# Fourth layer of a graph network: products with queries and channel sums taken for two pairs of edge tiles at once, values stored next to keys

**Trace summary.** How to read it: one execution, slowest core, us unless ns; L and a number is a source line. 1 busy time by engine, 2 the same in 40 slices (tenths; PEclk the granted TensorE clock), 3 DMA queues, 4 the chain that set the end, 5 groups by cost and what they waited for, 6 DMA issues and landing times. The chain is left out here.

```text
span 3924.3 us, 55865 instructions
## 1 busy us (share of the span) xinstructions
PE 2895.4 (74%) x12421; PEld 1992.5 (51%) x12421; DVE 2728.5 (70%) x6440; ACT 1937.4 (49%) x5841; POOL 2505.9 (64%) x2336
## 2 busy tenths in 40 slices
PE   5676764677777946777757688888887788888883
PEld 4454443444444634545533466666663466666662
DVE  4556567555553545666666599999996599999997
ACT  3544544111111332333334477877774377777775
POOL 4777773677775017777731788777761688777770
PEclk7767776889998977777778899999998899999996
DMA  4765554777777214444432799999983699999992
GB/s 150 162 161 144 159 159 102 215 233 231 230 226 202 68 57 130 133 131 133 134 74 94 193 222 220 212 219 213 211 186 120 177 223 219 219 210 216 216 206 83
DMA packets 364137, 676.12 MB, mean 172 GB/s; under 512 B 65281, under 2 KB 167665, under 8 KB 363826
## 3 DMA queue, kind: packets, MB, share of 16 engines
q0 software_dynamic: 162048, 406.78, 46.6%
q1 hardware_dynamic: 197666, 261.96, 20.5%
q10 hardware_dynamic: 4112, 3.83, 0.3%
HBM read 582.61 MB, written 89.74 MB: 171 GB/s over the span
## 5 line engine op out<-in xcount | busy, mean ns | idle before, releaser
L1779 POOL DMA_INDIRECT t_kv<-kv_tab,srcT x440 | 699.7, 1590 | 221.9 <-issue 116.7
L1981 PE MATMUL bank<-t_kv,t_oh 128*128 128x260 f32 x1760 | 529.3, 414 | 143.3 <-DVE acc L1849 95.7
L1340 POOL DMA_INDIRECT grow<-h_tab,srcT x440 | 417.0, 948 | 197.4 <-issue 96.9
L493 POOL DMA_INDIRECT grow<-h_tab,srcT x440 | 429.3, 976 | 164.5 <-issue 99.6
L1775 POOL DMA_INDIRECT t_kv<-kv_tab,srcT x440 | 440.0, 1000 | 134.1 <-issue 129.6
L808 POOL DMA_INDIRECT grow<-x_tab,srcT x440 | 416.0, 946 | 153.5 <-issue 92.7
L1951 PE MATMUL bank<-we,t_aT 128*128 128x256 f32 x1760 | 448.3, 401 | 22.1 <-DMA t_aT<-attrT_tab 21.2
L1934 ACT ACTIVATE t_kv<-t_kv 128x64 f32<-128x64 f32 x1760 | 461.7, 333 | 0.0
L1981 PEld LDWEIGHTS bank<-t_kv,t_oh 128*128 128x128 f32 x1760 | 291.5, 196 | 257.5 <-issue 118.3
L943 PE MATMUL bank<-grow,oh 128*128 128x272 f32 x880 | 299.1, 448 | 137.3 <-DMA grow<-x_tab,srcT 84.0
L1951 PEld LDWEIGHTS bank<-we,t_aT 128*128 128x128 f32 x1760 | 353.5, 204 | 78.2 <-DMA t_aT<-attrT_tab 22.8
(11 more groups left out here) (385 smaller groups left out, 5138.4 us busy)
## 6 DMA issues: line engine op xcount, KB each, us to landing
t_aT<-attrT_tab SPq DMA_DIRECT2D x110, 512.0 KB, 6.2
H<-in_edge_attr SPq DMA_DIRECT2D x440, 64.0 KB
attrT_tab<-H SPq DMA_DIRECT2D x55, 512.0 KB
t_ohT<-place_tab SPq DMA_DIRECT2D x110, 256.0 KB
H<-lo_tab SPq DMA_DIRECT2D x55, 256.0 KB
grow<-h_tab,srcT POOLq DMA_INDIRECT x880, 2.8
place_tab<-H SPq DMA_DIRECT2D x55, 256.0 KB, 2.9
wbig<-place_tab SPq DMA_DIRECT2D x55, 256.0 KB
```

Of the source, the lines that this page charges most:

```text
L493: nc.gpsimd.indirect_dma_start(out=grow[:, t % RA, :], out_offset=None, in_=h_tab, in_offset=bass.IndirectOffsetOnAxis(ap=srcT[:, t:t + 1] ...
L1340: nc.gpsimd.indirect_dma_start(out=grow[:, t % R2, :], out_offset=None, in_=h2_tab, in_offset=bass.IndirectOffsetOnAxis(ap=srcT[:, t:t + 1 ...
L1779: nc.gpsimd.indirect_dma_start(out=kv[:, u, :], out_offset=None, in_=kv_tab, in_offset=row, compute_op=ALU.add).then_inc(g_ready[u], 16)
L1981: nc.tensor.matmul(PS[4 + t % WIN3][:, 0:LHW], oh[:, t % OHS, :], kv[:, t % UB, F:KVW], start=True, stop=True).then_inc(products, 1)
```

**Timings so far.**

| what | before |
|---|---|
| time, median of 3 runs | 3932.28 us (3927.58 to 3939.14) |
| profiled execution, its own time | 3926.11 us |
| span of its core, mean granted TensorE clock | 3924.3 us, 0.865 |
| busy: PE, DVE, ACT, POOL | 2895.4, 2728.5, 1937.4, 2505.9 us |
| products with queries (L1813), one for each pair, in 2500 to 2700 us | 58, mean 681 ns |
| channel sums (L1819) in the same 200 us | 58, mean 683 ns |
| gathers of GpSimd, adding (L1779) and plain (L1775), 440 each | mean 1590 and 1000 ns |
| first and last product with queries | 2201.5 and 3849.7 us |

**Task.**

```python
q, k, v = (x @ Wq + bq), (x @ Wk + bk), (x @ Wv + bv)      # [n, 4, 64] each
e = (edge_attr @ We + be).reshape(-1, H, C)
k_j = k[src] + e
alpha = einsum('ehc,ehc->eh', q[dst], k_j) / sqrt(C)
ex = exp(alpha - segment_max(alpha, dst)[dst])
denom = segment_sum(ex, dst)
msg = (v[src] + e) * (ex / (denom[dst] + EPS))[..., None]
out = segment_sum(msg, dst).reshape(n, H * C) + x @ Ws + bs
# h = relu(conv(x, layer 1 weights)); out = conv(h, layer 2 weights); then x = layernorm(x + out)
```

**Modification.** The pairs of tiles are taken two at a time for the product with the queries and for the channel sum: one instruction of 1,024 columns stands for two of 512, done at the even step (product) and at the odd step (sum). The queries of two pairs lie in one PSUM tensor over two banks, and TensorE makes them together at the end of an odd step; there is one such buffer, where there were two of half the size. A row of `kv` is now keys, values, and then the four weights, where each head's weight stood behind its 64 value channels; so edge terms go onto keys and values by one instruction with a broadcast operand, on VectorE and on ScalarE. Even pairs are filled 7 pairs ahead and not 5, and the factor of the running sums is read one step later. The rescaling of the sums becomes two instructions. The tables of keys and values and the division by the sums follow the new order of the row.

```diff
@@ -126,7 +126,8 @@
         small = sb("small", [P, 3, 16, GRP])
         we = sb("we", [ED, F])
 
-        PS = [ctx.enter_context(nc.psum_tensor(f"bank{i}", [P, 512], F32)) for i in range(8)]
+        banks = [ctx.enter_context(nc.psum_tensor(f"bank{i}", [P, 1024], F32)) for i in range(4)]
+        PS = [banks[i // 2][:, i % 2 * 512:(i % 2 + 1) * 512] for i in range(8)]
 
         accf = acc[:, :, :].rearrange("p a b -> p (a b)")
...
@@ -1210,7 +1211,7 @@
         def softmax_at(p):
 
             b, k = (p // 8 - 1, p % 8) if p < PAIRS else (NBT - 1, p - PAIRS)
-            return (b, k) if b >= 0 and k < 3 else None
+            return (b, k) if b >= 0 and k < 4 else None
 
         class RunningSoftmax:
...
@@ -1727,7 +1727,7 @@
                         sp.wait_ge(x_out, NG * 16)
 
         UB = 40
-        AHEAD = 5
+        AHEAD = 7
         DVE_HEADS = 2
         OHS = 10
         WIN3 = 3
@@ -1742,23 +1742,22 @@
 
         def edge_order():
 
-            order = [p for p in range(AHEAD + 1) if not plain(p)]
-            for p in range(ET // 2):
-                order += [n for n in (p + AHEAD + 1,) if n < ET // 2 and not plain(n)]
-                order += [n for n in (p + 1,) if n < ET // 2 and plain(n)]
+            order = [p for p in range(AHEAD + 1) if not plain(p)] + [1]
+            for p in range(0, PAIRS, 2):
+                order += [n for n in (p + AHEAD + 1, p + 3) if n < PAIRS]
             return order, {p: j for j, p in enumerate(order)}
 
         def attend(layer):
             tag = f"t{layer}"
...
@@ -1798,32 +1797,30 @@
                             dve.wait_ge(e_ready, place[p] + 1)
                             for v in range(2):
                                 dve.wait_ge(g_ready[s + v], gathered(2 * p + v, UB))
-                            nc.vector.tensor_tensor(kv[:, s:s + 2, 0:F], kv[:, s:s + 2, 0:F], e, ALU.add).then_inc(k_added, 1)
-                            part = u_rows[:, s:s + 2, :, 0:C3]
-                            nc.vector.tensor_tensor(part, part, e.rearrange("p v (h c) -> p v h c", h=H3), ALU.add).then_inc(v_added, 1)
-                            dve.wait_ge(k_added, plains(p) + 1)
-
-                        def times_q(p):
-                            s = 2 * p % UB
-                            dve.wait_ge(q_ready, p + 1)
-                            for v in range(2):
-                                dve.wait_ge(g_ready[s + v], gathered(2 * p + v, UB))
-                            if p >= 2:
-                                dve.wait_ge(sums_done, p - 1)
-                            nc.vector.tensor_tensor(ks[:, p % 2, :, :], kv[:, s:s + 2, 0:F], PS[2 + p % 2][:, :].rearrange("p (v f) -> p v f", v=2), ALU.mult
-                                                    ).then_inc(q_used, 1)
-
-                        def sum_channels(p):
-                            b, i = 2 * p // NB, 2 * p % NB
-                            dve.wait_ge(q_used, p + 1)
-                            nc.vector.tensor_reduce(sm.al[:, b % 2, :, i:i + 2].rearrange("p h v -> p v h"), ks[:, p % 2, :, :].rearrange("p v (h c) -> p v h c", h=H3),
+                            part = kv[:, s:s + 2, 0:2 * F].rearrange("p v (a f) -> p v a f", a=2)
+                            nc.vector.tensor_tensor(part, part, e.unsqueeze(2).broadcast_to([P, 2, 2, F]), ALU.add).then_inc(edge_added, 1)
+
+                        def times_q(j):
+                            s = 4 * j % UB
+                            dve.wait_ge(q_ready, 2 * j + 2)
+                            for v in range(4):
+                                dve.wait_ge(g_ready[s + v], gathered(4 * j + v, UB))
+                            dve.wait_ge(edge_added, plains(2 * j + 2))
+                            if j >= 1:
+                                dve.wait_ge(sums_done, j)
+                            nc.vector.tensor_tensor(ks[:, :, :], kv[:, s:s + 4, 0:F], banks[1][:, :].rearrange("p (v f) -> p v f", v=4), ALU.mult).then_inc(q_used, 1)
+
+                        def sum_channels(j):
+                            b, i = 4 * j // NB, 4 * j % NB
+                            dve.wait_ge(q_used, j + 1)
+                            nc.vector.tensor_reduce(sm.al[:, b % 2, :, i:i + 4].rearrange("p h v -> p v h"), ks[:, :, :].rearrange("p v (h c) -> p v h c", h=H3),
                                                     AX, ALU.add).then_inc(sums_done, 1)
 
                         def weigh_first_heads(g):
                             dve.wait_ge(sm.w_ready, g // 2 + 1)
-                            dve.wait_ge(v_added, plains(4 * g + 4))
+                            dve.wait_ge(edge_added, plains(4 * g + 4))
                             u = g * HB % UB
-                            part, weights = u_rows[:, u:u + HB, 0:DVE_HEADS, 0:C3], u_rows[:, u:u + HB, 0:DVE_HEADS, C3:C3 + 1]
+                            part, weights = u_rows[:, u:u + HB, 0:DVE_HEADS, :], kv[:, u:u + HB, 2 * F:2 * F + DVE_HEADS].unsqueeze(3)
                             nc.vector.tensor_tensor(part, part, weights.broadcast_to([P, HB, DVE_HEADS, C3]), ALU.mult).then_inc(msg_ready, 1)
 
...
@@ -1836,8 +1833,10 @@
                             dve.wait_ge(sm.fm_taken, c + 1)
                             if c > 0:
                                 dve.wait_ge(added, c * NB)
-                            part = acc[:, ds(block_of_first, 1), 0:LHW].rearrange("p a (h c) -> p (a h) c", h=H3)
-                            nc.vector.tensor_tensor(part, part, sm.fm[:, :].unsqueeze(2).broadcast_to([P, H3, C3 + 1]), ALU.mult).then_inc(sm.rescaled, 1)
+                            part = acc[:, ds(block_of_first, 1), 0:F].rearrange("p a (h c) -> p (a h) c", h=H3)
+                            nc.vector.tensor_tensor(part, part, sm.fm[:, :].unsqueeze(2).broadcast_to([P, H3, C3]), ALU.mult)
+                            total = acc[:, ds(block_of_first, 1), F:LHW].rearrange("p a h -> p (a h)")
+                            nc.vector.tensor_tensor(total, total, sm.fm[:, :], ALU.mult).then_inc(sm.rescaled, 1)
 
                         def add_window(t, block_of):
...
@@ -1848,31 +1847,31 @@
                             window = acc[:, ds(block_of, 1), 0:LHW].rearrange("p a c -> p (a c)")
                             nc.vector.tensor_tensor(window, window, PS[4 + t % WIN3][:, 0:LHW], ALU.add).then_inc(added, 1)
 
-                        nc.vector.memset(u_rows[:, :, :, C3:C3 + 1], 0.0).then_inc(zeroed, 1)
+                        nc.vector.memset(kv[:, :, 2 * F:KVW], 0.0).then_inc(zeroed, 1)
                         sm.begin().then_inc(zeroed, 1)
                         dve.wait_ge(zeroed, 2)
                         blocks = following = None
                         for p in range(STEPS):
                             q, batch = p - LAG, softmax_at(p)
                             first = 2 * q - 2
-                            if p < PAIRS:
-                                if plain(p):
-                                    add_edge_terms(p)
-                                times_q(p)
-                            if batch:
-                                sm.dve(dve, step, batch[0], 2 * batch[1])
+                            if p < PAIRS and p % 2 == 0:
+                                add_edge_terms(p + 1)
                             if 1 <= q:
                                 add_window(first, blocks[first % HB])
-                            if p < PAIRS:
-                                sum_channels(p)
+                            if p < PAIRS and p % 2 == 0:
+                                times_q(p // 2)
+                            if batch:
+                                if batch[1] == 3:
+                                    sm.take_factor(dve, batch[0])
+                                sm.dve(dve, step, batch[0], 2 * batch[1])
+                            if p < PAIRS and p % 2 == 1:
+                                sum_channels(p // 2)
                             if 1 <= q:
                                 add_window(first + 1, blocks[(first + 1) % HB])
                             if q >= 0 and q % 4 == 0 and q < PAIRS:
                                 blocks = following
                             if batch:
                                 sm.dve(dve, step, batch[0], 2 * batch[1] + 1)
-                                if batch[1] == 2:
-                                    sm.take_factor(dve, batch[0])
                             if q >= 0 and q % 8 == 0 and q < PAIRS:
                                 rescale(q // 8, blocks[0])
...
@@ -1888,8 +1887,7 @@
                             act.wait_ge(e_ready, place[p] + 1)
                             if 2 * p >= UB:
                                 act.wait_ge(products, 2 * p + 2 - UB)
-                            nc.scalar.copy(kv[:, u:u + 2, 0:F], e)
-                            nc.scalar.copy(u_rows[:, u:u + 2, :, 0:C3], e.rearrange("p v (h c) -> p v h c", h=H3)).then_inc(filled, 1)
```

(60 more changed lines are left out.)

**Estimate beforehand.** VectorE was taken to set attention's pace: up to 121 us saved (46 merges, 75 waits), limited by DMA to 90, less 15 to 25 for the single query buffer: about -65 us, 3,867 us, range 3,830 to 3,915.

**Effect.** Slower: a run takes 0.52% more time than it did.

| | before | after |
|---|---|---|
| time, median of 10 runs each | 3930.83 us | 3952.69 us (3948.57 to 3959.07) |
| ratio after / before | | 1.0052, 95% interval 1.004 to 1.0064 |
| span of the profiled execution | 3924.3 us | 3951.2 us |

The account below looks back on a forecast made before the run.

Parts of the forecast that it names:

- VectorE sets the pace: In the two attention stages VectorE, busy 91%, sets the pace; taking work off it alone would give up to 121 us.
- A product, a channel sum and an edge addition are merged: On VectorE, three pairs of 512-column instructions per double pair become 1,024-column ones, saving 0.07 us each, 46 us over 220.
- The two softmax waits go: VectorE's waits behind the rescaling factor and TensorE's small transpose, about 88 us in both layers, mostly go; 75 us counted.
- DMA leaves about 90 us: In attention, DMA bytes stay; at 93 to 94% busy the limit is near 1,430 us of 1,520, 90 us less.
- The single query buffer costs 15 to 25 us: Twelve query products start only after the previous multiplication read both banks; VectorE has about 3 us other work; costs 15 to 25 us.
- the way to the slower side: Query products burst behind the scatter products; VectorE waits 0.7 us per double pair, 154 us against 121 saved; 3,965 us; slower 0.07.
- Filling 7 pairs ahead shortens nothing: Filling seven pairs ahead keeps the gathers fed and shortens nothing at the start or end; no gain counted.

**Why the prediction was wrong.**

The prediction was 3,867 us, 65 us less than before; measured were 3952.7 us, some 20 us more (ratio 1.0052).

The main cause is a ring between ScalarE and TensorE that the new order of TensorE made longer than VectorE's work. The twelve query products of two pairs now stand between the scatter and the edge products; ScalarE can't fill, and so can't make the next messages, before those edge products; TensorE can't scatter before those messages. Of each group of four double pairs (eight pairs of tiles, one round of the softmax), the two in which VectorE has no softmax parts pay: in the one with least work the ring takes 6.07 us, the distance of two products there is 6.15 us where it was 4.91, and in the other 6.61 us where it was 6.05. The two with softmax parts gained. Over the steady stretch two pairs take 6.93 us where they took 6.83. With the edge products moved ahead of the queries alone the kernel took 3880.0 us, with the fill moved behind the messages alone 3866.2 us, that is 1.2% and 1.5% less than before the change; both edits bring those two double pairs to 5.0 and 5.9 us. A ScalarE copy of 0.59 us added ahead of each fill made them 0.62 and 1.01 us longer (4102.5 us in all), and no longer at all with the edge products moved ahead (3926.9 us).

Point by point:

- **VectorE sets the pace, so what leaves it is gained.** This is the step that failed. It was true before, where VectorE stood still 43.7 us in 2300 to 2900, 38.1 us of that at two waits of the softmax and none for queries. It didn't stay true: VectorE is 90% busy after, against 92% before, and in half of the double pairs it waits for queries that the ring makes late. The prediction priced VectorE, the DMA engines and GpSimd, and asked of TensorE only whether the queries come in time for VectorE. It never followed ScalarE, at 75 to 80% busy, through its wait for the edge products, which the trace of before already showed (46.9 us in 2300 to 2900, 97.8 after).
- **A product, a channel sum and an edge addition are merged, worth 0.07 us each and 0.21 us per two pairs.** The size of one was right: a 1,024-column instruction stands 1.13 us ahead of its follower. The sum was too large. VectorE's busy time in two pairs is 0.922 x 6.83 = 6.29 us before and 0.900 x 6.93 = 6.23 us after, by the mean of the six stretches from 2300 to 2900; 0.06 us less. Counted from start to start without idle time, the three merges save 0.06, 0.04 (the channel sum, 1.15 us where two took 1.19) and 0.06 us, 0.16 and not 0.21. The second rescaling instruction gives back 0.02 us, and the four additions of windows 0.08, as they take 0.37 us each for 0.35: more of them end in a wait and don't overlap with a follower.
- **The two softmax waits go, up to 88 us in both layers, 75 allowed.** Right: 44.8 us in the first layer became 0.5, with a new wait of 9.8 us. The gain is in the time, too: the two double pairs with softmax parts got 0.66 us shorter, and 2.34 us in 16 of 40 groups, 1.33 us on average, merges included, or an estimated 73 us over 55 groups. The ring took 1.80 us from the other two, an estimated 99 us.
- **DMA leaves about 90 us.** Not reached in the changed kernel. With the fill moved behind the messages the DMA engines are 97% busy in 2500 to 2600 us, more than the 94% that the prediction took for the limit, and VectorE 95.9%; two pairs take 6.53 us. The sum of the prediction (65 us) is near what that kernel gave (ratio 0.9848, 60 us), but only with an edit that the change doesn't have.
- **The single query buffer costs 15 to 25 us.** VectorE waits 88.9 us for queries, which looks like this term, and like the way to the slower side that the prediction named (a burst of queries behind the scatter). That way was priced at 0.7 us of waits for each double pair, 154 us in all, and 3,965 us; the waits are 0.40 us on average, so that its nearness to the measured time is in part luck. The waits are a shadow of the ring: with the fill moved behind the messages, burst and buffer as they were, they fall from 36.7 to 0.6 us in 600 us. The burst matters as time in the ring; with the burst split in two the kernel took 3892.4 us.
- **Filling 7 pairs ahead shortens nothing.** Right: back at 5 pairs the kernel took 3951.9 us.

The Trainium skill, "Trainium Architecture — The Big Picture", section "What this means for kernel authors", has the engines run in parallel, a matmul on TensorE holding up a copy on VectorE only where a semaphore stands between them. This case's trace agrees: no compute engine is over 91% busy after in any 100 us of the steady stretches, and the ring consists of nothing but such waits and the order of two engines.

**What to carry to other kernels.**

When instructions are merged or bunched on one engine, write down each closed ring of waits through the other engines before counting the saving: take the instructions from one start to the next start of the same instruction, add the start-to-start distances, and compare with what the busiest engine has to do in that same piece. The mean period misleads: here it was 6.93 us, more than the ring's 6.07, and the ring still cost 1.1 us in a piece that needed 5.0. Where the work repeats in groups, compare the places of the group one by one; gains and losses can hide each other in the mean. An operation that feeds another engine belongs ahead of a burst that nobody in the ring waits for. The engine that shows the wait (here VectorE, for queries) need not be in the ring; where no engine is near full, look for a wait that grew on an engine that was never critical.

**What the hardware showed beyond that.**

In the kernel before, TensorE's clock fell in some groups of four double pairs, and these are the 16 that took 1.7 us more. Two neighbouring groups, TensorE's wait for the softmax, its eight edge products behind it, and VectorE's wait for the factor:

```profile
2503.99 0.33 PE L1267 MATMUL bank<-ident,t1s_top 128*128 128x128 f32 x1 [1.70 <-DVE t1s_top L1299]
2505.51 3.12 PE L1951 MATMUL bank<-we,t_aT 128*128 128x256 f32 x8
2532.23 0.33 PE L1267 MATMUL bank<-ident,t1s_top 128*128 128x128 f32 x1 [1.75 <-DVE t1s_top L1299]
2533.30 1.89 PE L1951 MATMUL bank<-we,t_aT 128*128 128x256 f32 x8
```

```profile
2509.64 0.22 DVE L1314 TENSOR_SCALAR t1s_fm<-bank,not_first 128x4 f32<-128x4 f32 x1 [1.95 <-PE bank L1271]
2536.19 0.22 DVE L1314 TENSOR_SCALAR t1s_fm<-bank,not_first 128x4 f32<-128x4 f32 x1 [0.25 <-PE bank L1271]
```

```profile
2505.00:2507.00 2.00, 2.00 (x6) 1.54 (x5) 1.97 (x6) 1.15 (x5) 1.39 (x3) 0.50 0.95 131
2533.00:2535.00 2.00, 2.00 (x11) 1.67 (x10) 1.97 (x7) 0.89 (x4) 1.49 (x2) 1.00 0.98 136
```

At a granted clock of 0.50, the lower of its two levels (1.2 GHz), the eight edge products took 3.12 us, at 1.00 they took 1.89 us, and VectorE waited 1.7 us longer for the factor. In the first layer ten such waits behind a fall make 19.7 of the 23.7 us, so that most of the larger softmax wait of before came with the slow clock. The changed kernel's granted clock is 1.00 in all of 2300 to 2900 and 3300 to 3800 us; why it doesn't fall there was not tested. The idle time right before doesn't tell the two groups apart, 1.70 us with a fall and 1.75 us without.

The clock also fell in the kernel with the added ScalarE copy, where TensorE stood 1.75 us for messages. TensorE's timeline there, then its stretches (columns as in the rows by stretch):

```profile
2587.01 1.11 PE L1983 MATMUL bank<-t_kv,t_oh 128*128 128x260 f32 x4 [1.75 <-ACT t_kv L1933]
2588.57 2.74 PE L1962 MATMUL bank<-H,t_ohT 128*128 x12 [0.45 <-issue]
```

```profile
2587.00:2588.50 1.50, 1.11 (x4) 0.65 (x4) 1.29 (x4) 1.47 (x5) 1.21 (x1) 0.96 0.53 50
2588.50:2591.50 3.00, 2.92 (x13) 2.22 (x14) 0.94 (x3) 0.82 (x4) 2.32 (x3) 0.50 0.92 145
```

At the clock of 0.50 the twelve query products took 2.74 us, where they took 1.47 us in the changed kernel at a clock of 1.00. A wait in the ring can so make the ring's own products slower, but not each does: at 2556.60 us the same 1.75 us of idle time left the clock at 1.00. In 11 of 36 groups of the two stretches the second double pair took 8.85 us with a fall and 7.82 without. With 17 such groups in the two attentions, each 1.2 us longer than the others, this makes an estimated 20 us of the 154 us that the addition cost. The Trainium skill, "TensorE: Matmul & The Clock Gate", section "Part 1: The HAM clock gate (the "warmup" mystery)", says that recent activity sets the clock between these two levels; the two levels here, 0.50 and 1.00, agree.
